# One difference of key and running maximum per chunk, with the constants as biases of ScalarE's rectifiers

### What is the reference?

```python
w, u = -jnp.exp(time_decay), time_first
def step(carry, kv_t):
    aa, bb, pp = carry
    kt, vt = kv_t
    ww = u + kt
    q = jnp.maximum(pp, ww)
    e1, e2 = jnp.exp(pp - q), jnp.exp(ww - q)
    y_t = (e1 * aa + e2 * vt) / (e1 * bb + e2)
    ww2 = pp + w
    q2 = jnp.maximum(ww2, kt)
    e1b, e2b = jnp.exp(ww2 - q2), jnp.exp(kt - q2)
    return (e1b * aa + e2b * vt, e1b * bb + e2b, q2), y_t
```

### What was edited?

Before, VectorE made two gaps for each chunk: `keep` = top + decay - key, and `e_old` = key + first - top. ScalarE's four rectifiers read these, with scale 1 or -1 and no bias. Now VectorE makes one gap, key - top, in place over `top`, and each of the four rectifiers reads it with a scale of 1 or -1 and a bias per channel: decay, -decay, -first or first. Two small tiles hold the negated constants. The waits for free buffers move from VectorE's gaps to ScalarE's rectifiers, and the scan of the running maximum of chunks 1 and 2 now waits for the four rectifiers of the chunk before.

```diff
+        decay_less = sb("decay_less", [P, DC])
+        first_less = sb("first_less", [P, DC])
...
             def exp_add_k(n):
-                act.wait_ge(state_gap_ready, n + 1)
+                c = n % DC
+                act.wait_ge(gap_ready, n + 1)
...
-                copy(add_k[n][:, :, 1:], keep[n][:, :, 1:], ACT.Relu).then_inc(add_k_arg, 1)
+                copy(add_k[n][:, :, 1:], gap(n), ACT.Relu, scale=-1.0, bias=decay[:, c:c + 1]).then_inc(add_k_arg, 1)
...
             def exp_keep(n):
-                act.wait_ge(add_k_arg, n + 1)
-                copy(keep[n][:, :, 1:], keep[n][:, :, 1:], ACT.Relu, scale=-1.0).then_inc(keep_arg, 1)
+                c = n % DC
+                act.wait_ge(gap_ready, n + 1)
+                if n in (1, 2):
+                    act.wait_ge(aa_ready, n)
+                    act.wait_ge(bb_ready, n)
+                copy(keep[n][:, :, 1:], gap(n), ACT.Relu, bias=decay_less[:, c:c + 1]).then_inc(keep_arg, 1)
...
             def exp_new(n):
-                act.wait_ge(out_gap_ready, n + 1)
+                c = n % DC
+                act.wait_ge(gap_ready, n + 1)
...
-                copy(e_new[n], e_old[n], ACT.Relu, scale=-1.0).then_inc(e_new_arg, 1)
+                copy(e_new[n], gap(n), ACT.Relu, scale=-1.0, bias=first_less[:, c:c + 1]).then_inc(e_new_arg, 1)
...
             def exp_old(n):
-                act.wait_ge(e_new_arg, n + 1)
-                copy(e_old[n], e_old[n], ACT.Relu).then_inc(e_old_arg, 1)
+                c = n % DC
+                act.wait_ge(gap_ready, n + 1)
+                if n in (1, 2):
+                    act.wait_ge(den_old_ready, n)
+                    act.wait_ge(num_old_ready, n)
+                copy(e_old[n], gap(n), ACT.Relu, bias=sm[:, 2, c:c + 1]).then_inc(e_old_arg, 1)
...
-                    v.tensor_scalar(decay[:, :], decay[:, :], -1.0, None, ALU.mult).then_inc(tables_step, 1)
+                    v.tensor_scalar(decay[:, :], decay_less[:, :], -1.0, None, ALU.mult).then_inc(tables_step, 1)
+                    v.tensor_scalar(first_less[:, :], sm[:, 2, :], -1.0, None, ALU.mult).then_inc(tables_step, 1)
...
             def scan_top(n):
                 dve.wait_ge(k_copied, n + 1)
                 if n in (1, 2):
-                    dve.wait_ge(out_gap_ready, n)
-                    dve.wait_ge(state_gap_ready, n)
-                dve.wait_ge(tables_step, 1 + 3 * DC)
+                    for used in (add_k_arg, keep_arg, e_new_arg, e_old_arg):
+                        dve.wait_ge(used, n)
+                dve.wait_ge(tables_step, 2 + 3 * DC)
...
-            def make_state_gap(n):
-                v.scalar_tensor_tensor(keep[n][:, :, 1:], top[n][:, :, 0:T], decay[:, c:c + 1],
-                                       k_ext[n][:, :, 1:], ALU.add, ALU.subtract).then_inc(state_gap_ready, 1)
-            def make_out_gap(n):
-                v.scalar_tensor_tensor(e_old[n], k_ext[n][:, :, 1:], sm[:, 2, c:c + 1],
-                                       top[n][:, :, 0:T], ALU.add, ALU.subtract).then_inc(out_gap_ready, 1)
+            def make_gap(n):
+                dve.wait_ge(top_ready, n + 1)
+                v.tensor_tensor(top[n][:, :, 0:T], k_ext[n][:, :, 1:], top[n][:, :, 0:T], ALU.subtract
+                                ).then_inc(gap_ready, 1)
...
                 if s == 22:
                     scan_top(0)
-                    make_state_gap(0)
-                if s == 23:
-                    make_out_gap(0)
+                    make_gap(0)
...
                 if s == 26:
-                    make_state_gap(1)
-                    make_out_gap(1)
+                    make_gap(1)
...
             scan_top(2)
-            make_state_gap(2)
+            make_gap(2)
             scan_top(3)
-            make_state_gap(3)
-            make_out_gap(2)
+            make_gap(3)
             inner(3)
-            make_out_gap(3)
             scan_bb(2)
             scan_aa(2)
             inner(4)
```

More of the change, by code:

```diff
@@ L240, in decoder_layer @@
         x1t_full, k_copied, top_ready = sem("x1t_full"), sem("k_copied"), sem("top_ready")
-        state_gap_ready, out_gap_ready = sem("state_gap_ready"), sem("out_gap_ready")
+        gap_ready = sem("gap_ready")
         add_k_arg, keep_arg, e_new_arg, e_old_arg = sem("add_k_arg"), sem("keep_arg"), sem("e_new_arg"), sem("e_old_arg")
@@ L728, in copy_k, with gap @@
                 if n in (1, 2):
-                    act.wait_ge(out_gap_ready, n)
-                    act.wait_ge(state_gap_ready, n)
+                    act.wait_ge(gap_ready, n)
                 copy(k_ext[n][:, :, 1:], bank[:, :].rearrange("p (b t) -> p b t", b=GB), ACT.Copy
                      ).then_inc(k_copied, 1)
+            def gap(n):
+                return top[n][:, :, 0:T]
             def exp_add_k(n):
-                act.wait_ge(state_gap_ready, n + 1)
+                c = n % DC
+                act.wait_ge(gap_ready, n + 1)
                 if n in (1, 2):
@@ L845, in slot @@
                 if s == 6:
-                    copy(decay[:, :], sm[:, 1, :], ACT.Exp).then_inc(decay_exp, 1)
+                    copy(decay_less[:, :], sm[:, 1, :], ACT.Exp).then_inc(decay_exp, 1)
                 if s >= PHASE - 1 and odd and n < 2 * PAIRS - 1:
@@ L1062, in decay_tables @@
                 else:
-                    dve.wait_ge(tables_step, 1 + DC)
+                    dve.wait_ge(tables_step, 2 + DC)
                     for c in range(DC):
@@ L1066, in decay_tables @@
                                         ).then_inc(tables_step, 1)
-                    dve.wait_ge(tables_step, 1 + 2 * DC)
+                    dve.wait_ge(tables_step, 2 + 2 * DC)
                     for c in range(DC):
@@ L1084, in scan_top @@
                 if n in (1, 2):
-                    dve.wait_ge(out_gap_ready, n)
-                    dve.wait_ge(state_gap_ready, n)
-                dve.wait_ge(tables_step, 1 + 3 * DC)
+                    for used in (add_k_arg, keep_arg, e_new_arg, e_old_arg):
+                        dve.wait_ge(used, n)
+                dve.wait_ge(tables_step, 2 + 3 * DC)
                 v.tensor_tensor_scan(flat3(top[n]), flat(decay_tab[n % DC]), flat3(k_ext[n]), NO_STATE,
                                      ALU.add, ALU.max).then_inc(top_ready, 1)
-            def make_state_gap(n):
-                c = n % DC
+            def make_gap(n):
                 dve.wait_ge(top_ready, n + 1)
[L1095 to L1098, removed]
-                v.scalar_tensor_tensor(keep[n][:, :, 1:], top[n][:, :, 0:T], decay[:, c:c + 1],
-                                       k_ext[n][:, :, 1:], ALU.add, ALU.subtract).then_inc(state_gap_ready, 1)
-            def make_out_gap(n):
[L1104 to L1108, removed]
-                v.scalar_tensor_tensor(e_old[n], k_ext[n][:, :, 1:], sm[:, 2, c:c + 1],
-                                       top[n][:, :, 0:T], ALU.add, ALU.subtract).then_inc(out_gap_ready, 1)
+                v.tensor_tensor(top[n][:, :, 0:T], k_ext[n][:, :, 1:], top[n][:, :, 0:T], ALU.subtract
+                                ).then_inc(gap_ready, 1)
             def scan_bb(n):
```

### What did one profiled run look like?

One profiled execution on the slowest core, in us unless ns is written; L12 is line 12 of the kernel. 1 busy time (PEld: TensorE's weight loads), 2 busy tenths in 40 slices (PEclk: granted clock), 3 DMA queues, 4 the chain that ended last, 5 costly groups with the idle time before them and its releaser, 6 DMA issues.

```text
span 431.0 us, 7173 instructions
## 1 busy us (share of the span) xinstructions
PE 375.7 (87%) x2384; PEld 336.9 (78%) x2384; DVE 300.3 (70%) x490; ACT 255.3 (59%) x634; POOL 279.2 (65%) x234
## 2 busy tenths in 40 slices
PE   0586899999999999999998899799878984949993
PEld 0375899999989999999997788698767863848882
DVE  0759787777878975576665778796972799756434
ACT  4357687777677757776767965797631365112230
POOL 3259568687586766879868799799910359911431
PEclk9999899999999999999999999999988989777997
DMA  8834463745642000415352442330100000000101
GB/s 273 304 140 161 165 227 113 260 151 187 245 140 67 19 1 29 154 34 187 104 181 70 167 147 89 122 117 12 49 2 2 0 1 1 2 0 0 50 0 50
DMA packets 13860, 43.33 MB, mean 101 GB/s; under 512 B 1600, under 2 KB 5568, under 8 KB 12288
## 3 DMA queue, kind: packets, MB, share of 16 engines
q1 hardware_dynamic: 11264, 29.63, 19.8%
q0 software_dynamic: 1728, 12.58, 9.1%
q10 hardware_dynamic: 832, 0.66, 0.5%
HBM read 29.23 MB, written 13.63 MB: 99 GB/s over the span
## 4 chain that ended last, share of the span: by engine, by line
PE 58%; DVE 11%; POOL 9%; issue 8%; ACT 4%; POOLq 0%; DVEq 0%; ACTq 0%
PE ring L360 10%; PE ring L362 10%; PE ring L361 10%; PE to_bank L478 5%; PE s_bank L461 4%; PE wo_bank L360 3%; PE wo_bank L361 3%; PE wo_bank L362 3%; PE to_bank L470 2%; DVE straight L947 2%; PE ring L403 1%; POOL unit_bufs L1353 1%; POOL coef L1370 1%; PE s_bank L458 1%; DVE stats L1017 1%
## 5 line engine op out<-in xcount | busy, mean ns | idle before, releaser
L1334 POOL TENSOR_TENSOR turned<-turned,cst 128x512 f32<-128x512 f32 x64 | 83.8, 1320 | 29.3 <-ACT turned L665 28.6
L947 DVE TENSOR_TENSOR straight<-ring,cst 128x512 f32<-128x512 f32 x64 | 43.8, 685 | 40.1 <-ACT turned L665 40.1
L360 PE MATMUL ring<-xt_hi,wset 128*128 128x512 f32 x128 | 53.2, 415 | 3.9 <-issue 1.6
L1353 POOL TENSOR_TENSOR unit_bufs<-unit_bufs,row_inv 128x512 f32<-128x512 f32 x32 | 33.3, 1040 | 30.3 <-DVE row_inv L999 30.3
L362 PE MATMUL ring<-xt_hi,wset 128*128 128x512 f32 x128 | 51.5, 403 | 0.0
L361 PE MATMUL ring<-xt_lo,wset 128*128 128x512 f32 x128 | 51.4, 402 | 0.0
L957 DVE TENSOR_TENSOR unit_bufs<-straight,turned 128x512 f32<-128x512 f32 x48 | 48.3, 1009 | 2.6 <-POOL turned L1334 2.6
L686 ACT ACTIVATE unit_bufs<-s_bank,neg_max 128x128 f32<-128x128 f32 x128 | 45.3, 372 | 7.7 <-DVE neg_max L992 7.7
L664 ACT ACTIVATE turned<-ring 64x512 f32<-64x512 f32 x64 | 38.2, 596 | 15.6 <-PE ring L362 14.7
L1348 POOL TENSOR_TENSOR wset<-early,wset 128x512 fp32r<-128x512 f32 x31 | 43.8, 1423 | 3.4 <-ACT wset L678 3.4
L360 PE MATMUL ring<-wset,xt_hi 128*128 128x256 f32 x128 | 36.8, 287 | 7.4 <-DVE straight L947 4.0
(11 more groups left out here) (195 smaller groups left out, 1101.2 us busy)
## 6 DMA issues: line engine op xcount, KB each, us to landing
stash<-wset SPq DMA_DIRECT2D x6, 1536.0 KB, 6.1
wset<-stash POOLq DMA_DIRECT2D x6, 1536.0 KB, 7.9
early<-in_w_qkv_dram SPq DMA_DIRECT2D x8, 512.0 KB, 3.5
stash<-wset SPq DMA_DIRECT2D x6, 512.0 KB, 2.9
wset<-stash POOLq DMA_DIRECT2D x6, 512.0 KB, 4.3
early<-in_w_qkv_dram SPq DMA_DIRECT2D x8, 256.0 KB, 3.5
early<-in_w_o_dram SPq DMA_DIRECT2D x8, 256.0 KB, 2.6
early<-in_lora_b_dram SPq DMA_DIRECT2D x9, 192.0 KB, 2.9
```

The costliest lines, as they stand in the source:

```text
L360: pe.matmul(dst, lh, rh, start=first, stop=False, skip_group_check=True)
L947: v.tensor_tensor(straight[m][:, :, :], bank_of(("proj", u, m))[:, :].rearrange("p (b t) -> p b t", b=GB), rope_cos[m].unsqueeze(1).to_bro ...
L1334: gp.tensor_tensor(turned[m][:, :, :], turned[m][:, :, :], rope_sin[m].unsqueeze(1).to_broadcast([P, GB, T]), ALU.mult).then_inc(turned_re ...
L1353: gp.tensor_tensor(prob[u % 2][:, :, :], prob[u % 2][:, :, :], row_inv[:, :].unsqueeze(2).to_broadcast([P, GB, T]), ALU.mult).then_inc(pro ...
```

### How fast was the old version?

| | before |
|---|---|
| time, median of 3 runs | 431.43 us (431.29 to 432.86) |
| profiled execution: its time, its span | 432.8 us, 431.0 us |
| mean granted TensorE clock | 0.959 |
| PE, share of the span | 87% |
| DVE, share of the span | 70% |
| ACT, share of the span | 59% |
| POOL, share of the span | 65% |
| chain that ended last: PE, DVE, POOL, issue, ACT | 58%, 11%, 9%, 8%, 4% |

### Faster or slower?

New time over old: 1.0026, so close to no change.

| | before | after |
|---|---|---|
| median, all runs | 432.78 us (431.29 to 433.03, 10 runs) | 433.56 us (432.38 to 434.82, 10 runs) |
| ratio to before | | 1.0026, 95% interval 1.0013 to 1.0038 |
| profiled execution: its time, its span | 432.8 us, 431.0 us | 432.38 us, 430.5 us |
| mean granted TensorE clock | 0.959 | 0.963 |
| VectorE busy | 300.3 us | 293.0 us |

The kernel became slower by 0.26%, about 1.1 us, although VectorE has 7.3 us less to do. (The ratio goes by all ten runs of each kernel; the two medians alone differ by 0.78 us, because three of the ten runs before took 431.3 to 431.4 us and the others 432.7 to 433.0.) Two things have to be kept apart from the change. The kernel before took 431.43 us in the median of its first three runs and 432.78 us over ten, so the absolute times of the forecast stood on a base 1.35 us low.

What follows compares the result with a forecast made beforehand. Bound by hand-overs among four engines in loop slots 22 to 30, and by VectorE then GpSimd in the tail. 431.4 - 0.74 - 0.4 + 0.2 = 430.5 us, with small savings 430.3; range 428.7 to 431.8.

Steps and rivals of the forecast that it cites:

- the price of ScalarE's passes: Loop and tail: ScalarE keeps its eight passes per chunk; the sum has no term for them.
- the sharing of the two engines: VectorE beside GpSimd: less contention, 0.4 us in the tail and small savings in the other slots.
- The late scan: Loop, chunk 1: scan waits until about 256.1 us, delaying the product at 258.02 by 0.8 us; counted as 0.2 us.
- the gap that stood on the chain: Tail, second gap of chunk 2: its removal starts the gated product and what follows about 0.74 us sooner.
- less contention: Tail: removing chunk 3's second gap brings scans forward, leaving less time beside GpSimd; 0.4 us saved.
- The second gap of chunk 1: Loop: VectorE waited 0.98 us for ScalarE after this gap, so removing it buys nothing.
- the small savings elsewhere: Other slots: small savings of contention bring the sum from 430.5 to 430.3 us.
- The forecast's way to the other side: Late scan costs 0.8 us and more in later slots, GpSimd's work takes back the tail's gain: 433.8 us.
- within 0.5%: Whole kernel: time changes by no more than 0.5% either way; chance 0.71.

### Why was the prediction wrong?

**The main cause.** The change made the kernel 0.26% slower, about 1.1 us, because the main loop lost 2.1 us while the tail gained 0.9. Two thirds of the loss of the loop, 1.4 us, come from the bias per channel on ScalarE's rectifiers. It makes a pass 0.70 to 0.73 us instead of 0.61 to 0.65, and this small delay turns the order of two engines round: in slot 29 VectorE's scan now starts 0.01 us ahead of GpSimd's spline coefficients, where it had started 0.19 us behind. Here the one that starts second is held, so the coefficients took 2.29 instead of 1.29 us, and they were on the path. Left out of the changed kernel, whose exponentials then lack the constants, the biases gave back 1.43 us of loop and the ratio fell from 1.0026 to 0.9984. Added as zeros to the kernel before, they cost 1.34 us of loop and a ratio of 1.0053. And with one wait added to the changed kernel that puts the coefficients first, the coefficients took 1.29 us again and the loop was 0.87 us shorter (ratio 1.0007, whose interval still meets that of the whole change). The remaining third, 0.7 us, is the scan of chunk 1, which now waits for chunk 0's rectifiers: with the difference in a tile of its own, which frees that scan, the loop was 0.73 us shorter.

**The step that failed: the price of ScalarE's passes.** The forecast said that ScalarE keeps its eight passes per chunk, and its sum has no term for them: a cost of nothing, because their count stays the same. Their count stays, their length does not: 0.1 us for each rectifier. No row of the kernel before that was read for the forecast had a bias per channel on a pass of 512 columns, and the forecast did not ask what the operand costs. Its trace could have told: the copy of the scaled input to `xt_hi`, which takes a scale per channel, took 0.68 to 0.69 us in its four passes of 128x512, and the copy to the same tile without one 0.59 to 0.60 us. The Trainium skill, "ScalarE: Activation LUTs", section "What ACT_TABLE_LOAD costs", says that each per-partition pointer operand adds about 93 ns; the trace agrees, 0.71 against 0.61 us.

**The step behind it: what a 0.1 us delay can do.** Even with the right price, a sum of durations along the path would have given a few tenths: with biases of zero in the kernel before, 0.37 us had come together when the coefficients of slot 29 started, and 0.96 us came with them. In the kernel before, GpSimd led VectorE by 0.19 us in slot 29, by 0.02 us in slot 28 and by 0.27 us at one place of the tail, and the second to start paid about 1 us. The change turned all three round, but only the one in slot 29 cost the path a whole microsecond; in the other two most of it came back in GpSimd's next instructions (in slot 28 two products took 2.54 instead of 3.48 us, in the tail a sum 1.18 instead of 1.98). The forecast named the sharing of the two engines only as something that would shrink with VectorE's work, 0.4 us in the tail and a little elsewhere, and did not look at who starts first. The Trainium skill, "SBUF — State Buffer", section "Who interferes with whom", states this as an exclusive lock between VectorE instructions with two SBUF inputs and GpSimd instructions that read SBUF. By that, an estimate, the coefficients of slot 29 would have waited out the scan's 1.22 us, and the trace agrees to 0.2 us: they took 1.00 us more than when they came first.

**The late scan: right in kind, too small.** The forecast saw that the scan of chunk 1 must wait for the last rectifier of chunk 0 and gave it 0.2 us, or 0.8 if it should run as long as before, as a delay of VectorE's next product. The scan did not delay that product: in the changed kernel without the biases, where the scan is as late, the product came 34.67 us after the scan of slot 22, against 34.73 us in the kernel before. The scan met GpSimd's product `e_old * bb` instead, which took 2.01 us where it had taken 1.18. The cost was 0.7 us, by the kernel with a tile of its own (0.73 us less) and by the one without biases (0.67 us left).

**The tail: the gap right, the rest too large.** The forecast gave 0.74 us for the gap that stood on the chain and 0.4 us for less contention, 1.14 us together. The gap gave 0.71 us, read at the gated product behind it, and the whole tail 0.92 us, which leaves 0.21 us for the rest. The scans did come forward by about twice one gap, as forecast (the first stood 8.37 us behind the scan of chunk 2's running maximum and now 6.99). Without the biases the tail gained 1.34 us, so 0.42 us of the gain was eaten by the longer rectifiers, which had become the chain between ScalarE's rounding and GpSimd's product. That the 0.4 us were contention was not tried by itself. With the change in the tail alone the kernel took 432.01 us against 432.43, a ratio of 0.9993 whose interval, 0.9979 to 1.0007, allows for the 0.9 us and for nothing.

**The second gap of chunk 1: right.** It was forecast to bring nothing in the loop, and VectorE only waited longer there, 2.68 us instead of 0.98.

**The range.** 428.7 to 431.8 us was missed by the median of 433.56. Of the 3.3 us between the forecast 430.3 and the result, 1.35 us is the base, which three runs had put at 431.43 and ten runs at 432.78; moved up by as much, the range would still have ended below the result, at 433.15. The rest is a rise where a fall of 1.1 us was forecast. In the profiles the loop lost 2.10 us instead of 0.2, the tail gained 0.92 instead of 1.14, and the small savings elsewhere, 0.2 us in the forecast, did not show. The forecast's way to the other side, 433.8 us, was to come by the late scan and by GpSimd taking back the tail's gain; the late scan cost 0.7 us, the tail kept its gain, and the biases were not in it. The outcome does lie within 0.5%, which had a chance of 0.71, but by a loss and a gain that partly cancelled and not by the reasoning; that is luck.

**What stays open.** The kernel before with zero biases was 2.3 us slower by its times (five runs), and its profile shows 1.3 us of that in loop and tail; the rest was not found. How the 1.4 us of the biases divide between the reversal in slot 29, the one in slot 28 and the plain sum of 0.1 us each is read from the traces (0.96 us at the coefficients of slot 29) and tried for slot 29 alone (0.87 us of loop given back, in one profile); the order in slot 28 and that in the tail were not changed by themselves.

### What carries over to other kernels?

Folding a constant into an instruction that another engine runs anyway is not free if the constant becomes an operand per channel, read from a tile: compare the length of a pass with and without it, not the count of passes. Where VectorE and GpSimd both read two tensors from SBUF, look in the timeline for the places where they start within a few tenths of a microsecond of each other, and see which one the path needs; then ask whether the lost time comes back in the instructions behind. A wait that gave the right one the lead shortened the loop by 0.87 us here, more than the pass removed from the chain of the tail gave (0.71 us). Writing a result in place makes the next user of the tile wait for all its readers; where there is room for another tile, price that wait first.

### What did the runs show of the hardware that was not expected?

A bias per channel costs a ScalarE pass of 128x512 about 0.1 us: 0.70 to 0.73 us against 0.61 to 0.65 us, in every kernel with biases, zeros included.

A lead of 0.02 us goes with a difference of 1 us: 286.39 against 286.41 us gave GpSimd 1.27 us and VectorE 2.34, 286.97 against 286.90 gave them 2.24 and 1.23. In slot 28 the scan came first in all five profiles that have the biases in the loop, and GpSimd in all three that do not. In the tail the scan came first in the four profiles that have the whole change there with its biases, and GpSimd's product took 2.27 to 2.29 us; in the other four GpSimd came first and its product took 1.29 or 1.30 us.

The recorded start is not always the whole of it. In slot 25 of the kernel before, the scan was recorded from 253.32 us and GpSimd's coefficients from 253.61, and it was the scan that took 2.69 us and the coefficients 1.30. In slot 26 it was the same with VectorE's first gap: recorded from 264.76 us, it took 2.25 us (0.75 us where nothing held it), beside a product of GpSimd recorded from 265.25 us that took 1.20. In both, GpSimd was issuing a transfer when VectorE's instruction was recorded as started, from 253.00 to 253.59 us in slot 25 and from 264.63 to 265.23 us in slot 26. The rows of GpSimd in slot 25:

```profile
253.00 0.59 POOL L1430 DMA_DIRECT2D wset<-stash  x1
...
253.61 1.30 POOL L1370 TENSOR_TENSOR coef<-spline_tab,knot_rows 96x512 f32<-96x512 f32 x1
```

The Trainium skill, "SBUF — State Buffer", section "Who interferes with whom", lets the first to issue win, and says elsewhere in that section, as something inferred, that descriptor generation by GpSimd needs the shared write interface. The recorded starts of these two slots do not follow the rule of the first, and whether the issuing of the transfer is why was not tried.
